# Shift steps of a node compaction in halves of 391 numbers, in a one-core graph layer

## What was changed

Each AND and each XOR over 782 numbers becomes two instructions of 391 numbers; the OR over the 782 - s numbers that a shift by s leaves becomes pieces of at most 391. The mask instruction, the semaphores and the order stay: only the last piece of an operation signals. `cut(n, size)` gives the slices.

```diff
+            halves = cut(NW, 391)
...
-                step(V.tensor_tensor(nui, nvi, nmi[i % 2], ALU.bitwise_and))
-                step(V.tensor_tensor(nvi, nvi, nui, ALU.bitwise_xor))
-                step(V.tensor_tensor(nvi[:, s:NW], nvi[:, s:NW], nui[:, 0:NW - s], ALU.bitwise_or))
+                for c in halves:
+                    ins = V.tensor_tensor(nui[:, c], nvi[:, c], nmi[i % 2][:, c], ALU.bitwise_and)
+                step(ins)
+                for c in halves:
+                    ins = V.tensor_tensor(nvi[:, c], nvi[:, c], nui[:, c], ALU.bitwise_xor)
+                step(ins)
+                for c in cut(NW - s, 391):
+                    ins = V.tensor_tensor(nvi[:, c.start + s:c.stop + s], nvi[:, c.start + s:c.stop + s], nui[:, c],
+                                          ALU.bitwise_or)
+                step(ins)
```

## The computation

```python
ar = (x * att_r).sum(-1)
er = ar[dst]
f_srt = jnp.concatenate([x[src], edge_attr], axis=-1) @ W1.T
el = (f_srt * att_l).sum(-1)
e = jax.nn.leaky_relu(er + el, NEG_SLOPE)
e_max = jax.ops.segment_max(e, dst, num_segments=N)
ex = jnp.exp(e - e_max[dst])
alpha = ex / jax.ops.segment_sum(ex, dst, num_segments=N)[dst]
h = jax.ops.segment_sum((x @ W2.T)[src] * alpha[:, None], dst, num_segments=N)
out = _layernorm_affine(h + bias)          # with gamma and beta
x = _layernorm(x + out, axis=-1)
```

## Where the time went without the edit

| | |
|---|---|
| Time, median of 3 | 940.07 us (939.98 to 944.78) |
| The profiled execution: its own time, its span | 948.19 us, 946.3 us |
| VectorE, GpSimd, ScalarE busy | 82%, 66%, 56% of the span |
| Indirect gathers, line 735, 392 of them | 405.7 us busy, 1035 ns mean |
| Share of the gathers in the chain that ended last | 14% of the span |
| Shift steps, by the timeline | 105.81 to 141.0 us |
| Store of the finished slots (128x782): issue, start of its reader | 142.23 us, 145.73 us |

### One profiled run, no edit

How to read it: one execution, slowest core, us unless ns; L and a number is a source line. 1 busy time by engine, 2 the same in 40 slices (tenths; PEclk the granted TensorE clock), 3 DMA queues, 4 the chain that set the end, 5 groups by cost and what they waited for, 6 DMA issues and landing times.

```text
span 946.3 us, 9925 instructions
## 1 busy us (share of the span) xinstructions
PE 376.8 (40%) x2274; PEld 351.9 (37%) x2274; DVE 776.2 (82%) x1781; ACT 533.6 (56%) x2027; POOL 627.2 (66%) x627
## 2 busy tenths in 40 slices
PE   1798799420668666666750654500000000000000
PEld 1688699400568666666750654400000000000000
DVE  7986999796787878988672779517899999999997
ACT  1322242000666666666842654503479999999997
POOL 4767887776777777777777750267777777776200
PEclk9996555555787777777965866555555555555555
DMA  5878448622533222332321320127756887887543
GB/s 204 308 230 308 145 125 306 175 81 40 177 68 74 65 61 63 71 68 63 76 53 35 68 51 14 42 63 243 246 175 227 299 282 254 291 308 261 180 154 146
DMA packets 90252, 144.35 MB, mean 153 GB/s; under 512 B 64746, under 2 KB 65817, under 8 KB 86252
## 3 DMA queue, kind: packets, MB, share of 16 engines
q1 hardware_dynamic: 62606, 86.76, 27.3%
q0 software_dynamic: 23120, 41.91, 16.4%
q10 hardware_dynamic: 4468, 15.07, 4.8%
HBM read 100.85 MB, written 46.03 MB: 155 GB/s over the span
## 4 chain that ended last, share of the span: by engine, by line
DVE 47%; POOL 19%; PE 13%; issue 9%; DMA 7%; ACT 4%; SPq 0%; DVEq 0%; POOLq 0%
POOL xs L735 14%; DVE prod L1559 8%; DVE xs L1552 6%; PE psA L1051 6%; DVE xs L1549 6%; DVE xs L1546 4%; PE psG L1062 4%; DVE xs L1545 3%; POOL xs L689 3%; DVE prod L1272 3%; DVE elb L1275 2%; DVE yard L1409 2%; ACT yard L885 2%; DMA xs<-in_x_dram 2%; DVE yard L1423 2%
## 5 line engine op out<-in xcount | busy, mean ns | idle before, releaser
L735 POOL DMA_INDIRECT xs<-in_x_dram,srcb x392 | 405.7, 1035 | 128.7 <-issue 126.3
L939 ACT ACTIVATE xs<-xs,arx 128x64 f32<-128x64 f32 (+1 forms) x748 | 249.6, 425 | 7.3 <-DVE arx L1567 7.3
L689 POOL DMA_INDIRECT xs<-slot_rows,qidx x196 | 194.6, 993 | 87.6 <-issue 57.6
L1051 PE MATMUL psA<-yard,xs 128*65 128x128 f32 x784 | 124.3, 320 | 27.5 <-DVE yard L1409 23.1
L1051 PEld LDWEIGHTS psA<-yard,xs 128*65 128x65 f32 x784 | 109.8, 167 | 31.9 <-DVE yard L1409 25.0
L1062 PE MATMUL psG<-w,yard 65*128 65x129 f32 x784 | 113.4, 300 | 0.0
L1062 PEld LDWEIGHTS psG<-w,yard 65*128 65x128 f32 x784 | 108.4, 218 | 0.0
L1409 DVE TENSOR_SCALAR yard<-iota,lrb,wb 128x128 f32<-128x128 f32 x392 | 106.0, 360 | 0.5
L872 ACT COPY yard<-psA 65x384 f32<-65x384 f32 x132 | 61.0, 462 | 72.2 <-PE psA L1051 52.6
L983 PEld LDWEIGHTS psG<-att,xs 128*128 128x128 f32 x416 | 91.3, 322 | 14.9 <-ACT xs L791 14.9
L983 PE MATMUL psG<-att,xs 128*128 128x2 f32 x416 | 87.1, 331 | 12.4 <-ACT xs L791 12.4
(11 more groups left out here) (256 smaller groups left out, 624.9 us busy)
## 6 DMA issues: line engine op xcount, KB each, us to landing
home<-in_x_dram SPq DMA_DIRECT2D x13, 1664.0 KB, 12.2
out_dram<-xs SPq DMA_DIRECT2D x13, 1664.0 KB, 6.8
slot_rows<-yard SPq DMA_DIRECT2D x64, 192.0 KB
xs<-in_x_dram ACTq DMA_DIRECT2D x23, 512.0 KB, 4.1
yard<-in_x_dram SPq DMA_DIRECT2D x14, 832.0 KB, 7.8
xs<-in_x_dram,srcb POOLq DMA_INDIRECT x392, 2.6
xs<-slot_rows,qidx POOLq DMA_INDIRECT x196, 3.6
attr_rows<-in_edge_attr_dram SPq DMA_DIRECT2D x1, 3125.0 KB, 20.4
```

The source lines that it names most:

```text
L689: gp.indirect_dma_start(to, None, table, bass.IndirectOffsetOnAxis(ap=numbers, axis=0)).then_inc(s, 16)
L735: gp.indirect_dma_start(xs[:, g % RING, 0:D], None, x[:, :], bass.IndirectOffsetOnAxis(ap=srcb[:, g:g + 1], axis=0)).then_inc(s_gs[c % GS] ...
L939: ins = A.activation(wt[i % WR][0:np_, j, :], wt[i % WR][0:np_, j, :], ACT.Identity, bias=fin[i % FN][0:np_, 2, j:j + 1], scale=fin[i % FN ...
L1051: ins = T.matmul(psA[0:E1, u % 2, j * BK:(j + 1) * BK], xs[:, (k * EP + b0 + j) % RING, :], hotw[u % 4][:, j, :], start=True, stop=True)
```

## Measured

New time over old: 0.9969, so close to no change.

| | before | with halves |
|---|---|---|
| Median of 20 | 942.58 us (938.95 to 946.4) | 940.1 us (937.74 to 941.85) |
| Ratio to before, 95% interval | | 0.9969 (0.9956 to 0.9982) |
| Profiled execution: span | 946.3 us | 940.0 us |
| The ten shift steps | 105.81 to 141.02, 35.2 us | 105.20 to 143.12, 37.9 us |
| GpSimd's instructions begun in them, mean | 20, 1.46 us | 27, 1.12 us |

The kernel is 2.5 us faster. The ratio compares the recorded runs of both kernels and need not be the quotient of the two medians, which is 0.9974. The two profiled spans lie 6.3 us apart, more than the medians: the one execution profiled of before took 948.19 us, more than any of its 20 timed ones. So the profiles tell where time moved, and the medians how much.

What follows compares the result with a forecast made beforehand. The prediction took GpSimd's gathers, not VectorE, as the bound from about 95 to 200 us; roughly 2.5 us gained at the score window, perhaps a little more, gave 940.07 - 3 = 937.1 us, between 933.5 and 940.3.

Steps and rivals of the forecast that it cites:

- long two-operand instructions of VectorE hold the gathers up: Beside the shift steps, VectorE's 0.97 us instructions were read as stretching GpSimd's gathers from 0.94 to 1.31 and 1.71 us.
- the 0.3 us that was forecast: Gain per gather beside the shift steps, if half of the excess of 0.37 and 0.77 us goes.
- the 6 to 7 us that were forecast for all of them: Total gain on GpSimd over the 20 gathers beside the shift steps, little of it expected to reach the end.
- VectorE would lose about 1 us: Cost on VectorE in the shift steps: 29 more instructions, about 1 us in all.
- 0.03 to 0.05 us an instruction: Cost on VectorE of one more instruction, taken from the slope of two profile rows.
- the store of the destination scores would cut the gain: At the score window, data there only at about 197.5 us would limit the gain to roughly 2.5 us.
- the gain would then reach the end through the edge scores: After the score window, the path runs to the edge scores, for which VectorE waits 7.82 us, and carries to the end.
- transfers might fall better: Perhaps a little gain beyond the roughly 2.5 us at the score window, through transfers that fall better.
- a gain of 3 us: Whole kernel: 3 us taken off 940.07 us, with 0.77 chance of staying within 0.5%.
- The 937.1 us itself: Predicted time of the whole kernel, 940.07 - 3, between 933.5 and 940.3 us.
- 2.5 us down to the score window: Gain left at the score window: issued at 199.99 us before, its data expected at about 197.5 us.

## Looking back

### Why the size of the prediction was right and its path wrong

The main cause: the halves let GpSimd through between VectorE's instructions, so that it issues the later gathers sooner, and the end of the kernel follows the last gather. From gather 60 to gather 85, just behind the steps, GpSimd needed 48.1 us with whole steps and 41.2 us with halves.

Some names first. Two small fetches that GpSimd issues among its 392 gathers matter here: the score window, which fetches the destination scores, and the edge window, which fetches the edge scores from the store of scores by rank. "Halo writes" are three stores of single numbers and their reload, from another queue, and "late" puts them behind the edge scores. VectorE works through the source scores in 14 rounds, counted from 0. In the profiles of seven kernels (times in us):

| kernel | edge scores begin | last gather issued | span | span less last gather |
|---|---|---|---|---|
| before | 223.20 | 560.16 | 946.3 | 386.1 |
| halves | 223.28 | 553.10 | 940.0 | 386.9 |
| halves, edge window before gather 122 | 221.40 | 558.28 | 944.8 | 386.5 |
| halves, windows before 125 and 136 | 221.90 | 547.37 | 934.2 | 386.8 |
| halves, halo writes late | 215.76 | 550.08 | 936.7 | 386.6 |
| before, halo writes late | 217.29 | 553.08 | 938.6 | 385.5 |
| quarters | 226.91 | 557.18 | 943.8 | 386.6 |

The last column stays within 1.4 us while the edge scores move by 11 us without the span following them: they came 7.5 us earlier with the halo writes put late, and the ratio to before stayed at 0.9969, as with the halves alone. With the edge window before gather 122 the edge scores came 1.9 us earlier than with halves and gather 130 7.3 us later, and the kernel was slower than before (947.54 us against 942.23). Rows are single executions: that of before lies 5.6 us above its median, the others within 2 us of theirs, so the row of before stands late beside them.

Point by point:

- That long two-operand instructions of VectorE hold the gathers up was right. Beside whole shift steps GpSimd's instructions took 1.46 us on average, beside halves 1.12, beside quarters 0.99, and 0.94 where nothing held them. The fall from whole to halves, 0.34 us, is the 0.3 us that was forecast, and the 6 to 7 us that were forecast for all of them were 6.9. The Trainium skill, in the page "SBUF — State Buffer", section "SBUF: two separate sides", describes a port pair that VectorE and GpSimd share, as an exclusive lock held for the whole instruction. By that section a VectorE operation with two SBUF inputs contends for it only with a GpSimd operation that reads SBUF. The gathers take their row numbers from SBUF, and the trace agrees in this: the shorter VectorE's instructions, the shorter the hold (1.46, 1.12 and 0.99 us).
- That VectorE would lose about 1 us was mis-sized: its ten steps grew by 2.7 us (35.2 to 37.9). From the start of one operation to the next a pair mostly needs 1.08 us where a whole needed 1.01, so one more instruction costs 0.07 us and 29 of them 2.0; the rest is in pieces and mask instructions that take longer now and then (0.70 us and not 0.57), perhaps held by GpSimd in their turn, which no run shows. The forecast had 0.03 to 0.05 us an instruction from two rows that do not give it: the whole took 0.97 us for 774 numbers, 1.25 ns each, and the four pieces 2.10 us for 1,792, 1.17 ns each.
- That the store of the destination scores would cut the gain was right: the score window was forecast for 197.5 us and went out at 197.79, after a wait of 7.27 us. Two misses cancelled in it: the store left 1.85 us later than before and not 1, and the window began 2.9 us behind it and not 3.5. With the operations cut into quarters of 196 numbers GpSimd was freed most, yet that store came so late that the kernel was slower than before (ratio 1.0022, interval 1.0004 to 1.0041).
- That the gain would then reach the end through the edge scores, for which VectorE waits, was wrong: they began at 223.28 us, and before at 223.20. The window that fetches them was issued 5.4 us earlier and took 8.8 us to land, where it had taken 3.3. What reached the end was the lead of the gathers. It was 5.5 us at gather 130 in these profiles (221.14 to 215.69), 1.5 us of it from ahead of the steps; rounds 0 to 8 began up to 0.5 us later than before, and round 9, which waits for gathers, came 5.8 us earlier.
- That transfers might fall better was right in one place: the store of scores by rank, sent off 2.5 us earlier, went out ahead of the halo writes (208.88 us against 210.81) and not behind the first of them (211.37 against 208.95), and GpSimd no longer waited 3.69 us for it. With the score window before gather 125 and the edge window before 136 it went out behind the first again (210.02 against 209.16), and a wait of 2.64 us was back; with the halo writes late it was gone in whole steps too.
- The time: a gain of 3 us was forecast, 2.5 us measured (942.58 to 940.1). The 937.1 us itself was 3.0 us low, as it was counted from the median of three runs of before, 940.07. The forecast put 2.5 us down to the score window. In the profiles of before and of the halves this moved by 2.2 us, of which 1.5 us stood at gather 60 already; with the halo writes late in both, where the profiled executions lie within 0.8 us of their medians, it moved by 1.7 us (197.57 to 195.91). That the sum held by another path is partly luck, as the wait that went at the edge window was not in it.

What stays open is how the 2.5 us divide between the earlier score window and the vanished wait at the edge window. With the halo writes late in both, whole steps took 940.43 us (ratio 0.9984, 0.9963 to 1.0005) and halves 939.29 (0.9969, 0.9944 to 0.9995), but those intervals overlap. Nor is it shown that the wait of 3.69 us stands in every execution of before; its twenty times spread from 938.95 to 946.4 us, those of the halves only from 937.74 to 941.85.

### What to carry to other kernels

Where GpSimd issues gathers, look in the timeline for gathers that lengthen in step with VectorE's two-operand instructions; cutting those frees the gathers, and each cut costs VectorE a little, so the best piece is not the shortest. Then follow the engine that was freed past its next wait: here most of an 8.6 us lead ended at a window that had to wait for VectorE's own later store. And ask which of two streams the next stage waits for last, since a stage that starts on time may still be waiting for the other stream 240 us later.

### What the hardware showed beside this

Three stores of single 4-byte numbers, 0.1 KB each, held much larger transfers. With them under way the fetch of the edge scores took 8.8 us with halves and 11.5 us where it went out before gather 122; with them and their reload moved behind, 3.2 us in both kernels tried. The store of the scores by rank, 196 KB, landed 8.2 us after its issue in the kernel before, where it went out behind the first of the three stores, and within 3.0 us where it went out 2.2 us ahead of them, with the edge window before gather 122. In five profiles with the stores in place the edge scores began 2.8 to 3.8 us after the reload that follows these stores was issued (223.28 after 220.20 with halves), whenever the fetch itself had gone out. What in these stores holds the others is open. For a reader of profiles: a transfer that suddenly lands late may be held by one that moves next to nothing.
